# Gate and up in seven block products, and the down projection as its own phase

**Trace summary.** How to read it: one execution, slowest core, us unless ns; L and a number is a source line. 1 busy time by engine, 2 the same in 40 slices (tenths; PEclk the granted TensorE clock), 3 DMA queues, 4 the chain that set the end, 5 groups by cost and what they waited for, 6 DMA issues and landing times.

```text
span 377.9 us, 6007 instructions
## 1 busy us (share of the span) xinstructions
PE 362.4 (96%) x2212; PEld 299.0 (79%) x2212; DVE 258.0 (68%) x418; ACT 184.7 (49%) x319; POOL 154.1 (41%) x130
## 2 busy tenths in 40 slices
PE   8996999999899999989999999999999999999996
PEld 6786887887677778668888888888888888888885
DVE  2856889989899876898777777444854445554435
ACT  2672599879899784453324323322422423422320
POOL 8700699999999987453334443000000000000000
PEclk9998999999999999999999999999999999999999
DMA  7998699746541500692000000000300000000002
GB/s 246 379 265 230 159 255 278 175 106 204 132 95 16 167 15 2 231 423 98 0 0 0 0 0 0 0 0 0 113 0 0 0 0 0 0 0 0 1 0 111
DMA packets 15604, 34.96 MB, mean 93 GB/s; under 512 B 2176, under 2 KB 7296, under 8 KB 14784
## 3 DMA queue, kind: packets, MB, share of 16 engines
q1 hardware_dynamic: 15296, 34.18, 29.8%
q10 hardware_dynamic: 288, 0.52, 0.4%
HBM read 26.04 MB, written 7.34 MB: 88 GB/s over the span
## 4 chain that ended last, share of the span: by engine, by line
PE 55%; DVE 1%; issue 0%
PE ps L1836 18%; PE ps L1838 18%; PE ps L1837 18%; DVE X L1271 1%; DVE w13L L1265 0%
## 5 line engine op out<-in xcount | busy, mean ns | idle before, releaser
L1836 PE MATMUL ps<-x2HL,w13H 128*128 128x512 f32 x224 | 87.7, 392 | 0.0
L1838 PE MATMUL ps<-x2HL,w13L 128*128 128x512 f32 x224 | 87.2, 389 | 0.0
L1837 PE MATMUL ps<-x2HL,w13H 128*128 128x512 f32 x224 | 87.2, 389 | 0.0
L480 POOL TENSOR_TENSOR PL<-E,PH 128x512 f16<-128x512 f32 x64 | 75.1, 1191 | 5.9 <-ACT PH L760 3.0
L491 POOL TENSOR_TENSOR wres<-wres,gsc 128x1536 f32<-128x1536 f32 x14 | 42.1, 3007 | 44.3 <-DVE hf L1284 44.3
L779 ACT ACTIVATE T<-ps 128x512 f32<-128x512 f32 x28 | 16.7, 597 | 75.3 <-PE ps L1838 75.3
L787 ACT ACTIVATE hH<-hf 128x512 fp32r<-128x512 f32 x28 | 17.7, 633 | 66.1 <-DVE hf L1284 66.1
L1838 PEld LDWEIGHTS ps<-x2HL,w13L 128*128 128x128 f32 x224 | 42.1, 188 | 8.8
L1837 PEld LDWEIGHTS ps<-x2HL,w13H 128*128 128x128 f32 x224 | 42.1, 188 | 8.6
L1836 PEld LDWEIGHTS ps<-x2HL,w13H 128*128 128x128 f32 x224 | 42.1, 188 | 8.3
L1277 DVE SCALAR_TENSOR_TENSOR A<-T,ps 128x512 f32<-128x512 f32 x28 | 19.2, 685 | 40.9 <-ACT T L779 40.9
(11 more groups left out here) (100 smaller groups left out, 629.1 us busy)
## 6 DMA issues: line engine op xcount, KB each, us to landing
wres<-in_wff SPq DMA_DIRECT2D x14, 768.0 KB, 7.8
Qst<-qscr SPq DMA_DIRECT2D x21, 256.0 KB, 4.4
ct<-in_ctxt SPq DMA_DIRECT2D x8, 256.0 KB, 4.3
X<-in_x SPq DMA_DIRECT2D x8, 256.0 KB, 4.8
x2HL<-kscr SPq DMA_DIRECT2D x24, 64.0 KB, 3.3
qscr<-QTH SPq DMA_DIRECT2D x3, 512.0 KB, 3.4
qscr<-QTL SPq DMA_DIRECT2D x3, 512.0 KB, 3.9
out<-X SPq DMA_DIRECT2D x6, 256.0 KB, 2.6
```

The source lines that it names most:

```text
L480: pool.tensor_tensor(PL[:, g % NL, :], E[:, g % NE, :], PH[:, g, :], ALU.subtract).then_inc(pL_ok, 1)
L1836: pe.matmul(out_ap, aH, bH, start=start, stop=False)
L1837: pe.matmul(out_ap, aH, bL, start=False, stop=False)
L1838: return pe.matmul(out_ap, aL, bH, start=False, stop=stop)
```

**Old kernel.**

- median of 3 runs: 380.49 us (379.91 to 382.82)
- the profiled execution: 379.62 us, its span 377.9 us
- TensorE busy: 362.4 us, 96%
- VectorE busy: 258.0 us, 68%
- ScalarE busy: 184.7 us, 49%
- GpSimd busy: 154.1 us, 41%

**Reference program.**

```python
# x: 8 batches x 128 tokens x 512; layernorm -> cross attention (32 heads, 8 of keys) -> feed-forward
x = x + tanh(g_xattn) * attention(layernorm(x), ctx)          # 16 columns a head, Wq, Wk, Wv, Wo
n = layernorm(x)                                              # 1024 tokens x 512
g = n @ dequant(w1).T                                         # w1, w3: 1792 x 512, a scale per 128x128 block
u = n @ dequant(w3).T
y = (silu(g) * u) @ dequant(w2).T                             # w2: 512 x 1792
out = x + tanh(g_ffn) * y
```

**Change tried.** Gate and up are computed for all 1024 tokens and two chunks (a "pair") at a time, as a 2x2 block product: the contraction of 512 in two blocks of 256, the tokens in two of 512, the hidden columns in two of 128. Instead of eight block products there are seven, with four sums of weight blocks (S1 to S4, made on GpSimd) and four of activation blocks (T1 to T4, made on VectorE for each token tile as it leaves attention); all sums are split in high and low too. The products' results are combined on VectorE, from PSUM to PSUM or SBUF. For five of the seven pairs, two of the seven products, which need only the first half's tokens, are done early as "fillers" in and behind attention. A scale is applied as its ratio to the greatest of its row of blocks: to the fillers on GpSimd, to the other weights on ScalarE, sixteen pieces a pair. The remaining factor goes into tanh and the gating. h of all chunks stays in SBUF, and the down projection follows for all eight token tiles in eight banks. The residual X is written to HBM and read back, since its place holds the staged weights in between.

```diff
+            def scale_filler(i):
+                w = F[FW_OF[i]][:].rearrange("p (a n) -> p a n", n=P)
+                v = nsc[:, i * 4 * KB:i * 4 * KB + 2 * KB].unsqueeze(2).broadcast_to([P, 2 * KB, P])
+                pool.wait_ge(sc_ok, NSCALED)
+                pool.wait_ge(fill_in[i], 16)
+                pool.tensor_tensor(w, w, v, ALU.mult).then_inc(filler_scaled, 1)
+
+            def sums_of_weights(p):
+                st = stage[p % 2].rearrange("p (f m c) -> p f m c", f=2, m=2)
+                a11, a12 = st[:, 0, :, 0:TWO], st[:, 0, :, TWO:2 * TWO]
+                a21, n22 = st[:, 1, :, 0:TWO], st[:, 1, :, TWO:2 * TWO]
+                s1, s2, s3, s4 = (WS[p % 2][:, i, :, :] for i in (S1, S2, S3, S4))
+                if p > 1:
+                    pool.wait_ge(p3_ps, 2 * (p - 1))
+                pool.wait_ge(st_scaled, p + 1)
+                pool.tensor_tensor(s1, a21, n22, ALU.subtract).then_inc(s_ok, 1)
+                pool.wait_ge(s_ok, 4 * p + 1)
+                pool.tensor_tensor(s2, s1, a11, ALU.subtract).then_inc(s_ok, 1)
+                pool.tensor_tensor(s3, a11, a21, ALU.subtract).then_inc(s_ok, 1)
+                pool.wait_ge(s_ok, 4 * p + 2)
+                pool.tensor_tensor(s4, a12, s2, ALU.subtract).then_inc(s_ok, 1)
+
...
+            def blocks_low(p):
+                L, H = WL[p % 2], WH[p % 2]
+                st = stage[p % 2].rearrange("p (f m c) -> p f m c", f=2, m=2)
+                pool.wait_ge(ha_ok, p + 1)
+                if p >= NFILL:
+                    pool.tensor_tensor(L[:, A11, :, :], st[:, 0, :, 0:TWO], r32(H[:, A11, :, :]), ALU.subtract)
+                    pool.tensor_tensor(L[:, A12, :, :], st[:, 0, :, TWO:2 * TWO], r32(H[:, A12, :, :]), ALU.subtract)
+                pool.tensor_tensor(L[:, N22, :, :], st[:, 1, :, TWO:2 * TWO], r32(H[:, N22, :, :]), ALU.subtract).then_inc(wl_ok, 1)
+                pool.wait_ge(s_ok, 4 * p + 4)
+                for i in range(2):
+                    pool.wait_ge(hs_ok, 2 * p + i + 1)
+                    pool.tensor_tensor(L[:, S1 + 2 * i:S3 + 2 * i, :, :], WS[p % 2][:, S1 + 2 * i:S3 + 2 * i, :, :],
+                                       r32(H[:, S1 + 2 * i:S3 + 2 * i, :, :]), ALU.subtract).then_inc(wl_ok, 1)
+
...
+            def tanh(n, bank, c):
+                need(act, h_ok, n - 1)
+                act.activation(TA[:, n % 2, :], bank, ACT.Tanh, scale=hm[:, c:c + 1]).then_inc(t_ok, 1)
...
+            def scale_stage(p, f):
+                if f == 0:
+                    act.wait_ge(stage_in[p % 2], 16 * (p // 2 + 1))
+                for k in range(2 * KB):
+                    c = (f * 2 * KB + k) * P
+                    i = p * 4 * KB + f * 2 * KB + k
+                    a = act.activation(stage[p % 2][:, c:c + P], stage[p % 2][:, c:c + P], ACT.Copy, scale=nsc[:, i:i + 1])
+                if f == 1:
+                    a.then_inc(st_scaled, 1)
...
+            for p in range(FPAIRS):
+                if p + 1 < FPAIRS:
+                    blocks_high(p + 1)
+                if p >= NFILL:
+                    for m in range(2):
+                        act.wait_ge(p1_ps, 2 * (p - NFILL) + m + 1)
+                        snap(p, m, ABANK[m])
+                if p + 1 < FPAIRS:
+                    sums_high(p + 1)
+                if p >= NFILL:
+                    act.wait_ge(p2_ps, 2 * (p - NFILL) + 1)
+                    tanh(nh(p, 0), ABANK[0], 2 * p)
+                if p + 2 < FPAIRS:
+                    scale_stage(p + 2, 0)
+                if p == FPAIRS - 1:
+                    w2_high(0)
+                    h_high(0)
+                act.wait_ge(c22_ok, 2 * p + 1)
+                tanh(nh(p, 1), BBANK[0], 2 * p + 1)
+                if p + 2 < FPAIRS:
+                    scale_stage(p + 2, 1)
+                if p == FPAIRS - 1:
+                    w2_high(1)
+                    h_high(1)
+                act.wait_ge(c21_ok, 2 * p + 1)
+                tanh(nh(p, 2), CBANK[0], 2 * p + 1)
+                act.wait_ge(c12_ok, 2 * p + 1)
+                tanh(nh(p, 3), DBANK[0], 2 * p)
+            for j in range(2, NCH):
+                if j == NCH - 2:
+                    act.wait_ge(h_ok, 4 * FPAIRS)
+                w2_high(j)
+                h_high(j)
+            for t in range(1, NBATCH, 2):
...
+            def token_differences(n, bank):
+                i = n - HT
+                at = slice(i * P, (i + 1) * P)
+                b12 = bank[:, 0:TWO].rearrange("p (k n) -> p k n", k=2)
+                b22 = bank[:, TWO:2 * TWO].rearrange("p (k n) -> p k n", k=2)
+                dve.wait_ge(x2T_ps, n + 1)
+                need(dve, tL_ok, i)
+                dve.tensor_tensor(Tf[:, 0], b12, x2F[:, 0, :, at], ALU.subtract).then_inc(diff_ok, 1)
+                dve.wait_ge(diff_ok, 3 * i + 1)
+                dve.tensor_tensor(Tf[:, 1], b22, Tf[:, 0], ALU.subtract).then_inc(diff_ok, 1)
+                dve.wait_ge(diff_ok, 3 * i + 2)
+                dve.tensor_tensor(Tf[:, 2:4], Tf[:, 1].unsqueeze(1).broadcast_to([P, 2, 2, P]), x2F[:, :, :, at],
+                                  ALU.subtract).then_inc(diff_ok, 1)
+
+            def b22_low(n, bank):
+                i = n - HT
+                at = slice(i * P, (i + 1) * P)
+                dve.wait_ge(b22H_ok, i + 1)
+                dve.tensor_tensor(xL26[:, B22, :, at], bank[:, TWO:2 * TWO].rearrange("p (k n) -> p k n", k=2),
+                                  r32(xH26[:, B22, :, at]), ALU.subtract).then_inc(b22L_ok, 1)
+
+            def t_low(n):
+                i = n - HT
+                at = slice(i * P, (i + 1) * P)
+                dve.wait_ge(tH_ok, i + 1)
+                dve.tensor_tensor(xL26[:, T1:T4 + 1, :, at], Tf[:], r32(xH26[:, T1:T4 + 1, :, at]), ALU.subtract).then_inc(tL_ok, 1)
...
+            def filler_low(i):
+                dve.wait_ge(fH_ok, i + 1)
+                dve.tensor_tensor(FL[FW_OF[i]][:], F[FW_OF[i]][:], r32(FH[FW_OF[i]][:]), ALU.subtract).then_inc(fL_ok, 1)
...
+            def second_sums(p):
+                need(dve, c12_ok, 2 * p)
+                for m in range(2):
+                    dve.wait_ge(snap_ok, max(SNAP_G[p], SNAP_U[p]) if p < NFILL else 2 * p + m + 1)
+                    dve.wait_ge(p6_ps, 2 * p + m + 1)
+                    dve.tensor_tensor(u2(p, m), BBANK[m], hf[p][:, m, 1 - m, :], ALU.add).then_inc(u2_ok, 1)
+
+            def third_sums(p):
+                need(dve, c22_ok, 2 * p)
+                for m in range(2):
+                    dve.wait_ge(u2_ok, 2 * p + m + 1)
+                    dve.wait_ge(p7_ps, 2 * p + m + 1)
+                    dve.tensor_tensor(U3[m][:], CBANK[m], u2(p, m), ALU.add).then_inc(u3_ok, 1)
+
+            def results_22(p):
+                for m in range(2):
+                    dve.wait_ge(u3_ok, 2 * p + m + 1)
+                    dve.wait_ge(p5_ps, 2 * p + m + 1)
+                    dve.tensor_tensor(BBANK[m], DBANK[m], U3[m][:], ALU.add).then_inc(c22_ok, 1)
+
+            def results_21(p):
+                for m in range(2):
+                    dve.wait_ge(p4_ps, 2 * p + m + 1)
+                    dve.tensor_tensor(CBANK[m], CBANK[m], u2(p, m), ALU.add).then_inc(c21_ok, 1)
+
+            def results_12(p):
+                for m in range(2):
+                    dve.wait_ge(p3_ps, 2 * p + m + 1)
+                    dve.tensor_tensor(DBANK[m], DBANK[m], u2(p, m), ALU.add).then_inc(c12_ok, 1)
+
+            def piece(p, what):
+                n = nh(p, what)
+                f, half, banks, done = ((0, 0, ABANK, None), (1, 1, BBANK, c22_ok), (1, 0, CBANK, c21_ok), (0, 1, DBANK, c12_ok))[what]
+                silu(n, banks[0])
+                if done is not None:
+                    dve.wait_ge(done, 2 * p + 2)
+                else:
+                    dve.wait_ge(p2_ps, 2 * (p - NFILL) + 2)
+                gated(n, banks[1], hf[p][:, f, half, :], 2 * p + f)
+
+            def w2_low(j):
+                dve.wait_ge(w2H_ok, j + 1)
...
+            token_differences(5, W0)
             dve.wait_ge(stats2, 8)
             dve.wait_ge(x2n_ok, 6)
             mean2(7)
+            b22_low(5, W0)
             dve.wait_ge(mean2_ok, 8)
             epsilon2(7)
-            dve.wait_ge(x2H_ok, 6)
-            x2_low(5, W0)
+            filler_silu(1)
+            filler_low(3)
+            t_low(5)
             dve.wait_ge(rs2_ok, 8)
             shift2(7)
-            silu(1, 1)
-            dve.wait_ge(x2H_ok, 7)
-            x2_low(6, W1)
-            h_low(0, 0)
-            dve.wait_ge(x2H_ok, 8)
-            x2_low(7, W2)
-            gated(1, 1)
-            h_low(1, 1)
-            w2_low(1, 1, 1)
-
-            feed_forward(dve, ffn)
-            final(1)
+            token_differences(6, W1)
+            b22_low(6, W1)
+            filler_gated(1)
+            filler_silu(3)
+            t_low(6)
+            token_differences(7, W2)
+            filler_gated(3)
+            b22_low(7, W2)
+            filler_low(4)
```

(233 more changed lines are left out.)

489 lines of the change are left out of this document (268 added, 221 removed).

**Estimate beforehand.** TensorE bounds the kernel from the last turned tile: pair 0 at 184 us, 804 matmuls 182.7, loop 2 and tail 3.3 give a 372 us span; 2.6 us to the median gives 374.6, likeliest put at 373, range 366 to 381.

**Outcome.** Change in run time: +6.8%.

The kernel with the change takes 406.59 us (404.99 to 410.14, 4 runs) against 380.4 us, a ratio of 1.0684 with a 95% interval of 1.0618 to 1.0749: 26 us slower. The profiled execution has a span of 403.3 us, against 377.9 us.

A forecast was written before the change was run, and what follows sets the result against it.

The forecast's parts named there:

- The saving: Gate and up: 672 matmuls become 588, removing 84 x 0.227 = 19.1 us, all on the path.
- the forecast's rival: Pairs' loop: TensorE-VectorE-ScalarE chain costs each of seven pairs 2 us beside the transition's loss, about 385 us; chance of slower 0.10.
- The loop: Pairs' loop: 16 PSUM operations, 10.9 us on VectorE, fit against 60 matmuls, 13.6 us; 2 us lost in all.
- the transition's sum: Attention to pairs: last turn about 164 us, filler five 176.5, pair 0 at 182, plus 2 us for stretched splits: 184.
- the effect: Transition: splits with both operands in SBUF stretch while GpSimd runs (3.07 us against 0.68), adding 2 us.
- The down projection: After the pairs: it keeps its 336 matmuls, paced at 0.227 us like the rest.
- The tail: End of the kernel: 3.3 us, added to 368.7 us for a span of 372 us.

**Why the prediction was wrong.**

It was forecast that seven block products instead of eight take 84 matmuls, 19.1 us, off the path, that the transition from attention gives much of it back, and that the time ends at 373 us (366 to 381). It ended at 406.59 us.

- **The saving was right.** Matmuls fell from 2212 to 2128. The pairs' loop of 468 matmuls ran without one wait of TensorE, so the chain of combinations on VectorE, the forecast's rival, cost no wait. The loop was put down for 2 us, for want of slack on VectorE, and lost 2.8 us by a slower pace (0.2327 us a matmul, not 0.2267): the size came near by luck.
- **The step that failed: the transition's sum, which put the first pair (pair 0) at 184 us. It was 208.3 us.** The forecast did see that differences and splits stand ahead of the last normalisation, and put the last turn (the transposition of a token tile on TensorE) at 164 us. It came at 179.42 us. It added up VectorE's durations, with waits only for the fillers, and left out that VectorE, ScalarE and TensorE each run their own queue in order. A normalisation stood on VectorE behind the low split of a tile, that behind its high split on ScalarE, that behind a copy which waited for TensorE, and TensorE waited for the normalisation of the tile before. TensorE idled 21.7 us from 164 to 207 us, and the half clock (granted 0.50 from 170 to 182 us, the 1.2 GHz level, matmuls 0.43 us apart) fell on much of what it did between. In all the transition lost 29.4 us, and 3.1 us in the kernel before.
- **This is the main cause of the slowdown, and it is shown.** With the same operations in another order in the transition, normalisations first and the first pair's weights scaled sooner, the kernel took 390.33 us instead of 406.59: 16 of the 26 us. With the order as it was and most of the tiles' extra work left out (most of the third difference and of the splits of the four sums) it took 401.71 us, only 5 us less. The order costs more than the work. In the better order the same omission gave 4 us more (386.60 us). What each of the moved operations gave was not tried.
- **Attention was taken as unchanged, and it ended 8.9 us later.** Seven operations on scales, of at most 112 columns, were put on VectorE in its busiest stretch. Three of them took 0.84, 0.94 and 1.12 us, each until 0.03 us after a GpSimd operation ended; TensorE waited 4.10 us behind them and ran on at half clock (granted 0.50 from 71.4 to 76 us). Moved to a place beside a long GpSimd operation, one took 3.96 us, and the kernel 403.89 us; moved to a gap, the kernel took 401.12 us. The last of these kernels ended attention 4.3 us late, so some 4.6 of the 8.9 us are these operations; the late end itself varies by 2.6 us between traces with the same attention. The rest was not tried. The forecast knew the effect, 3.07 us where 0.68 us was usual, but applied it to the large splits of the transition alone.
- **The down projection was taken as free of loss, and lost 6.6 us.** One wait of 1.87 us came at its start, for the last pair's h, behind the splits for the down projection on VectorE. One of 2.41 us came before the last two chunks, since the buffer of the high half of h has two places and both chunks are needed at once; matmuls 0.43 us apart followed it. With the last two chunks not merged the span was 3.4 us shorter, but the time (403.15 us) does not tell it from the kernel with the change.
- **The tail was right**: 3.3 us from the last matmul to the end, as before.

At the forecast's pace of 0.227 us the errors are 24.3 us at pair 0 (8.9 in attention, 15.4 in the transition), 0.6 in the loop and 6.5 in the down projection: 31.4 us, where the forecast span of 372 us and the 403.3 us are 31.3 us apart.

Open: with the better order and the work left out, pair 0 still starts about 7 us after matmuls alone would allow (188.28 less 11.3 us that attention is late, against 170.3: in the kernel before, TensorE was done with the work ahead of this point at 159.5 us, plus 48 matmuls of 0.2267). Fillers' copies and low halves are what TensorE waits for there, at most 1.72 us each; it was not followed further. Why matmuls are 2.6% slower in the pairs is open as well.

**What to carry to other kernels.**

Where a change puts work between two phases, write down for each engine what stands ahead of the operation that TensorE needs next, and follow every wait back over the queues until it reaches TensorE itself: a sum of durations on the busiest engine gives a bound from below, and in this case it missed 15 us of the transition, with no engine more than half busy from 164 to 207 us. Put the short operations that release another engine first, and the long splits behind them. Before a few tiny operations are added to a full engine, look at what GpSimd runs beside them: in this case the price of three of them was the rest of its operation and not their size.

**What the runs showed of the hardware.**

- A VectorE operation on 28 columns took 0.18, 0.84 and 3.96 us in three places, ending 0.03 to 0.04 us after the GpSimd operation beside it in the two long cases. The reduction next to it kept 0.26 us, and the reciprocal 0.31 to 0.33 us, with a GpSimd operation beside it too (67.64 to 68.90 us).
- Operations of 512 columns with one operand in PSUM kept their 0.64 to 0.75 us through the whole kernel, with GpSimd up to 91% busy, while the low split of 1024 columns with two SBUF operands took 1.22 to 3.38 us.
- 32-bit matmuls of 512 columns were paced at 0.2267 us in the down projection (325 to 384 us) and at 0.2327 us in the pairs, both with the granted clock at 1.00 and no waits; at the 1.2 GHz level they were 0.43 us apart.
- The down projection has the same two waits of TensorE in the two kernels with the better order (1.88 and 1.87 us at its start). With the work left out, matmuls 0.43 us apart followed both waits, and it took 84.5 us; with the work in, they followed neither, and it took 81.3 us.
